# The gate's logits and counts are placed earlier among TensorE's matmuls of layer e

## The chip, the cores and the metric

The kernel runs on one core of one Trainium2 chip. The metric is the device time of one execution in microseconds (us). The engines are TensorE (PE; its weight loads are shown apart as PEld), VectorE (DVE), ScalarE (ACT), GpSimd (POOL) and SyncE (SP), which issues most DMAs. Each works through its own instructions in order; semaphores tie them together.

## What is computed

x has 64 graphs of 128 nodes with 128 features. First a graph network of three layers with a fixed 128 x 128 weighting (the square of `adj`), then a mixture of eight experts, each with a residual and after a layer normalisation:

```python
x = x + gnn(layernorm(x))     # a = adj * adj
    # h = relu(a @ (x @ W1)); h = relu(a @ (h @ W2)); a @ (h @ W3)
x = x + ffn(layernorm(x))
    # logits = x @ gate_w + gate_b; probs = softmax(logits); idx = argmax
    # pos = running count of tokens per expert - 1; kept = pos < C
    # y = (relu(x @ w1[idx] + b1) @ w2[idx] + b2) * prob * kept
```

A token's place among those of its expert (`pos`) needs the counts of all tokens before it.

## The kernel before

Four graphs make a group (512 tokens); there are 16 groups, and `step(i)` of each engine (i from 0 to 15) works on group i's layers d, e and f, on the first layers (a, b, c) of group i + 1, and on the gate of group i - 1. Everything is written out by hand: each engine's `step` lists its work in the order in which the engine does it. A second phase, the experts, follows the 16 steps.

In TensorE's step the parts are: `layer_d` (four chunks of six split matmuls; split means three matmuls of high and low parts, lines 892, 893 and 896), `layer_f` of the group before, `layer_a`, `layer_b` of the next group, `gate_t` (transposes of xn2, line 1004), `layer_e` in four chunks of three split matmuls into one bank (bank5), `gate_logits` (line 1020), `gate_counts` (lines 1030, 1032 and 1035), `layer_c` (line 945) and `layer_e_turned` (transposes of u, line 981).

The gate of group g is a chain over the engines:

- DVE writes xn2 (line 677), PE transposes it (`gate_t`), ScalarE copies it from the bank to xn2_t (line 429).
- `gate_logits` waits for xn2_t and for the slot numbers of the group before; its four matmuls take xn2_t as weights.
- DVE's `route` (lines 694 to 714) starts from the logits. Its sixth instruction writes `chosen` (line 702), a one-hot mark of the expert; two more end the softmax.
- `gate_counts` waits for `chosen`; its five small bfloat16 matmuls count tokens.
- DVE's `slot_of` (lines 720 to 726) turns the counts into slot numbers, POOL scatters the tokens' rows by them (line 373), and SP loads `taken` for the experts from there once the scatters have landed.

On DVE the order of a step is: residual of the group before (line 654, after `layer_f`), its statistics, low parts of d and a (lines 633 and 576), xn2, the first normalisation of group i + 2, the statistics of group i + 3 (they end in ve, line 602), `route`, `slot_of`, then low parts of c and e. In steps 13 and 14 there is no group i + 3, and in step 14 none i + 2 either.

On ScalarE u_t (line 466) follows the end of `layer_e`, and `layer_e_turned` on PE waits for it. On POOL a step is: the power of the second normalisation (line 380), the power of the first (line 346), the scatter.

Of the kernel before, what the change touches and what calls it, by code (L numbers as in the profile page):

```python
# [46 lines left out]
def adj_gnn_moe_kernel(nc, x, adj, gnn_w1, gnn_w2, gnn_w3, gate_w, gate_b, w1, b1, w2, b2, out):  # L47
# [9 lines left out]
    J1, J2 = H1 // P, H2 // P  # L57
# [25 lines left out]
    with ctx:  # L83
# [803 lines left out]
        def _(pe):  # L887
            mm = nc.tensor.matmul

            def split(ps, stat_h, stat_l, mov_h, mov_l, start, stop, low_wait=None):  # L890

                mm(ps, stat_h, mov_h, start=start, stop=False)  # L892
                mm(ps, stat_l, mov_h, start=False, stop=False)  # L893
                if low_wait:
                    low_wait()
                return mm(ps, stat_h, mov_l, start=False, stop=stop)  # L896
# [15 lines left out]
            def layer_a(g):  # L912


                if g > 0:
                    pe.wait_ge(xn_set, GB * g + GB)
                for j in range(GB):
                    if g == 0:
                        pe.wait_ge(xn_set, j + 1)
                    op = mm(ps_a[:, j * P:(j + 1) * P], xn[:, j, :], at_f[:, :], start=True, stop=True)  # L920
                op.then_inc(a_done, 1)
# [15 lines left out]
            def layer_c(g, chunks=range(J1)):  # L937

                if 0 in chunks and g > 0:
                    pe.wait_ge(h1_set, 2 * g + 2)  # L940
                for c in chunks:
                    for j in range(GB):
                        if g == 0 and c == 0 and j % 2 == 0:
                            pe.wait_ge(h1_set, j // 2 + 1)
                        op = mm(ps_b[c][:, j * P:(j + 1) * P], h1[:, j, c * P:(c + 1) * P], at_f[:, :],  # L945
                                start=True, stop=True)
                    op.then_inc(c_done, 1)

            def layer_d(g, k, halves=range(J1)):


                if k >= 2:
                    pe.wait_ge(h2_l_set, J2 * g + k - 1)
                for c in halves:
                    if k == 0:
                        pe.wait_ge(ah_h_set, J1 * g + c + 1)
                    cols = slice(k * P, (k + 1) * P)
                    lw = (lambda: pe.wait_ge(ah_l_set, J1 * g + c + 1)) if k == 0 else None
                    op = split(ps_d[k % 2][:, :], gw2_h[:, c, cols], gw2_l[:, c, cols], ah_h[:, c, :], ah_l[:, c, :],
                               c == 0, c == J1 - 1, lw)  # L960
                if J1 - 1 in halves:
                    op.then_inc(d_done, 1)

            def layer_e(g, chunks):

                if g == 0 and 0 in chunks:

                    pe.wait_ge(w_high, 2 + J1)
                    pe.wait_ge(w_low, 2 + J1)
                for k in chunks:  # L970
                    pe.wait_ge(h2_l_set, J2 * g + k + 1)
                    op = split(ps_e[:, :], gw3_h[:, k, :], gw3_l[:, k, :], h2_h[:, k, :], h2_l[:, k, :],
                               k == 0, k == J2 - 1)
                if J2 - 1 in chunks:
                    op.then_inc(e_done, 1)
# [8 lines left out]
            def layer_f(g):  # L984


                if g > 0:
                    pe.wait_ge(x1_set, g)
                pe.wait_ge(u_h_set, g + 1)
                split(ps_f[:, :], at_h[:, :], at_l[:, :], u_h[:, :], u_l[:, :], True, True,  # L990
                      lambda: pe.wait_ge(u_l_set, g + 1)).then_inc(f_done, 1)

            def gate_t(g, last=False):

                if not last:
                    pe.wait_ge(xn2_set, GB * g + GB)

                    pe.wait_ge(ax_h_set, g + 3)
                    pe.wait_ge(ax_l_set, g + 3)
                for j in range(GB):  # L1000

                    if last:
                        pe.wait_ge(xn2_set, GB * g + j + 1)
                    op = nc.tensor.transpose(ps_a[:, j * P:(j + 1) * P], xn2[:, j, :], ident[:, :])
                op.then_inc(t_done, 1)

            def gate_logits(g):
                pe.wait_ge(xn2_t_set, g + 1)
                if g == 0:

                    pe.wait_ge(b1_set, 1)
                    pe.wait_ge(consts, 9)

                if g > 0:
                    pe.wait_ge(slot_set, g)
                if g == NG - BACK:

                    mm(ps_base, ones[:, :], chosen[g % 2][:, GB, :], start=True, stop=True)
                for j in range(GB):
                    op = mm(ps_logit[:, j, :], xn2_t[:, j * P:(j + 1) * P], gate_sb[:, :], start=True, stop=True)  # L1020
                op.then_inc(logit_done, 1)

            def gate_counts(g):


                first_back = g == NG - BACK
                c = chosen[g % 2]
                flat = ps_s[:, GB * E:2 * GB * E]
                pe.wait_ge(chosen_set, g + 1)
                mm(flat, before[:, :], c[:, 0:GB, :].rearrange("p g e -> p (g e)"), start=True, stop=False)  # L1030
                for d in range(1, GB):
                    op = mm(flat[:, d * E:], ones[:, :], c[:, 0:GB - d, :].rearrange("p g e -> p (g e)"),
                            start=False, stop=first_back and d == GB - 1)
                if not first_back:
                    op = mm(ps_count, ones[:, :], c[:, GB, :].unsqueeze(1).to_broadcast([P, GB, E]),
                            start=False, stop=True)
                op.then_inc(count_done, 1)

            def transposes(n):
                pe.wait_ge(xe_set, n + 1)  # L1040
                for t in range(TILES[n]):
                    op = nc.tensor.transpose(ps_t[:, t * P:(t + 1) * P], xe[:, t, :], ident[:, :])
                op.then_inc(xt_done, 1)

            def hidden(n, piece):
                e, _, at, nt = list(spans(n))[piece]
                c = slice(at * P, (at + nt) * P)
                if n < HEADS:
                    pe.wait_ge(w1_h_set, e + 1)
                    pe.wait_ge(w1_l_set, e + 1)  # L1050
                pe.wait_ge(xe_h_set, n + 1)
                for k in range(FC):
                    cols = slice(k * P, (k + 1) * P)
                    if piece > 0:

                        pe.wait_ge(hid_set, FC * (pieces_before(n) + piece - 1) + k + 1)
                    split(ps_h[k][:, c], w1_h[:, e, cols], w1_l[:, e, cols], xe_h[:, c], xe_l[:, c], True, True,
                          (lambda: pe.wait_ge(xe_l_set, n + 1)) if k == 0 else None).then_inc(hid_done, 1)
# [34 lines left out]
            def step(i):  # L1093
                first, last = i == 0, i == NG - 1
                layer_d(i, 0, range(1))
                if not first:
                    layer_f(i - 1)
                layer_d(i, 0, range(1, J1))
                layer_d(i, 1)
                if not first and not last:  # L1100
                    layer_a(i + 1)
                layer_d(i, 2)
                layer_d(i, 3)
                if last:
                    layer_e(i, range(2))
                    gate_t(i - 1, last)
                    layer_e(i, range(2, 3))
                    pe.wait_ge(xn2_t_set, i)
                    transposes(0)
                    gate_logits(i - 1)  # L1110
                    layer_e(i, range(3, J2))
                    hidden(0, 0)
                    layer_e_turned(i)
                    gate_counts(i - 1)
                else:
                    layer_b(i + 1, range(GB // 2))
                    if not first:
                        gate_t(i - 1)
                    layer_b(i + 1, range(GB // 2, GB))
                    layer_e(i, range(1))  # L1120
                    if not first:
                        gate_logits(i - 1)
                    layer_e(i, range(1, J2))
                    if not first:
                        gate_counts(i - 1)
                    layer_c(i + 1, range(J1 - 1))
                    layer_e_turned(i)
                    layer_c(i + 1, range(J1 - 1, J1))
# [53 lines left out]
```

## Time and profile before

| what | value |
|---|---|
| median of three runs | 409.31 us (408.34 to 410.35) |
| the profiled execution | 408.34 us, of which its span is 406.6 us |
| PE busy | 386.2 us, 95% |
| DVE busy | 323.2 us, 79% |
| ACT busy | 212.8 us, 52% |
| POOL busy | 191.6 us, 47% |

The page's times come from the profiled execution. Its span runs from the first to the last instruction. Step i is named by its number in `step(i)`; step 7, for one, has its transposes of u at 131.32 us. Starts and lengths in a timeline are in us from the span's start; an end is the sum of both. An engine's busy share is a mean over the 16 steps and the experts' phase.

### The profile page before, as it was taken

The page shows a single profiled execution, that of the slowest core. Times are in us where ns is not written, and L with a number is a line of the kernel's source. Part 1 is how long each engine was busy: PE and PEld are TensorE (multiplying, and loading weights), DVE is VectorE, ACT ScalarE, POOL GpSimd, SP SyncE. Part 2 cuts the span into 40 slices and gives each one's busy share as a digit, 9 for nine tenths or more (in the row PEclk, how much of TensorE's full clock was granted, in tenths as well). Part 3 has the DMA queues.
Part 4 walks back from the last instruction along what each step waited for, and adds up shares of the span by engine and source line. Part 5 has one row for each costly group of instructions (what it writes and reads, how often), then busy time and mean ns, then how long its engine had stood idle before and what let it go on. Part 6 is the DMA issues. An engine that isn't in the chain of part 4 may idle for free. (4 is left out here: it accounts for less than half of the span.)

```text
span 406.6 us, 7395 instructions
## 1 busy us (share of the span) xinstructions
PE 386.2 (95%) x2596; PEld 345.9 (85%) x2596; DVE 323.2 (79%) x1083; ACT 212.8 (52%) x424; POOL 191.6 (47%) x191
## 2 busy tenths in 40 slices
PE   7999999999999999999999999999999999999930
PEld 6888888888888888888888878998989898989930
DVE  5689888988988988988987777786877877786770
ACT  3544544644644644544544435556666666666630
POOL 2211542442442442452451440457787565487774
PEclk9999999999999999999999999999999999999995
DMA  7970254333333323311301206105312132311000
GB/s 220 343 251 27 83 165 118 102 102 112 112 91 111 114 88 112 104 42 57 98 11 53 66 14 158 36 10 149 93 47 65 32 80 60 81 46 53 4 21 32
DMA packets 50196, 36.23 MB, mean 89 GB/s; under 512 B 4644, under 2 KB 44554, under 8 KB 50160
## 3 DMA queue, kind: packets, MB, share of 16 engines
q1 hardware_dynamic: 39216, 25.98, 21.7%
q0 software_dynamic: 4608, 6.64, 5.1%
q10 hardware_dynamic: 6336, 3.15, 2.7%
q8 instruction: 20, 0.33, 0.4%
q14 instruction: 16, 0.13, 0.1%
HBM read 19.52 MB, written 19.17 MB: 95 GB/s over the span
## 5 line engine op out<-in xcount | busy, mean ns | idle before, releaser
L413 POOL DMA_INDIRECT out<-y,res_row x80 | 91.2, 1140 | 36.7 <-issue 28.7
L373 POOL DMA_INDIRECT slots<-row,slot_no x64 | 64.8, 1013 | 74.8 <-DVE slot_no L726 56.4
L505 ACT ACTIVATE hid<-bank,b_t 128x512 f32<-128x512 f32 (+1 forms) x100 | 56.8, 607 | 44.1 <-PE bank L896 43.7
L1072 PE MATMUL bank<-w_sb,hid 128*128 128x128 f32 x640 | 75.3, 275 | 0.0
L1072 PEld LDWEIGHTS bank<-w_sb,hid 128*128 128x128 f32 x640 | 73.3, 192 | 0.0
L462 ACT ACTIVATE h_h<-bank 128x512 fp32r<-128x512 f32 x64 | 38.3, 598 | 57.2 <-PE bank L896 57.2
L892 PE MATMUL bank<-ah_h,gw_h 128*128 128x512 f32 x128 | 53.1, 415 | 0.3 <-DVE h_l L633 0.3
L346 POOL TENSOR_TENSOR rstd<-ve,minus_half 128x4 f32<-128x4 f32 x16 | 16.5, 1033 | 77.3 <-DVE ve L602 77.3
L896 PE MATMUL bank<-ah_l,gw_h 128*128 128x512 f32 x128 | 50.4, 394 | 0.0
L893 PE MATMUL bank<-ah_h,gw_l 128*128 128x512 f32 x128 | 50.3, 393 | 0.0
L633 DVE SCALAR_TENSOR_TENSOR h_l<-bank,h_h 128x512 fp32r<-128x512 f32 x64 | 43.7, 683 | 2.7 <-ACT h_h L462 2.2
L892 PE MATMUL bank<-xe_h,w_h 128*128 128x512 f32 (+1 forms) x100 | 36.8, 368 | 0.0
L896 PE MATMUL bank<-xe_l,w_h 128*128 128x512 f32 (+1 forms) x100 | 35.0, 350 | 0.0
L893 PE MATMUL bank<-xe_h,w_l 128*128 128x512 f32 (+1 forms) x100 | 34.9, 349 | 0.0
L945 PE MATMUL bank<-at_f,h 128*128 128x128 f32 x256 | 34.8, 280 | 0.0
L576 DVE TENSOR_TENSOR xe_l<-bank,xe_h 128x512 fp32r<-128x512 f32 (+1 forms) x21 | 13.9, 664 | 26.0 <-ACT xe_h L429 26.0
L945 PEld LDWEIGHTS bank<-at_f,h 128*128 128x128 f32 x256 | 31.1, 192 | 0.1
L892 PEld LDWEIGHTS bank<-ah_h,gw_h 128*128 128x128 f32 x128 | 24.2, 189 | 5.3 <-DVE h_l L633 1.2
L896 PEld LDWEIGHTS bank<-ah_l,gw_h 128*128 128x128 f32 x128 | 24.0, 188 | 5.5
L576 DVE TENSOR_TENSOR ah_l<-bank,ah_h 128x512 fp32r<-128x512 f32 x32 | 22.1, 692 | 7.7 <-ACT ah_h L429 6.6
L893 PEld LDWEIGHTS bank<-ah_h,gw_l 128*128 128x128 f32 x128 | 24.2, 189 | 4.0
L514 ACT ACTIVATE y<-y_bias,taken 128x128 f32<-128x128 f32 x80 | 25.5, 396 | 3.8 <-DVE y_bias L795 3.8
(120 smaller groups left out, 834.9 us busy)
## 6 DMA issues: line engine op xcount, KB each, us to landing
slots<-no_row SPq DMA_DIRECT2D x4, 1320.0 KB, 8.6
row<-in_x SPq DMA_DIRECT2D x16, 256.0 KB, 3.0
out<-row SPq DMA_DIRECT2D x16, 256.0 KB, 3.3
taken<-slots SPq DMA_DIRECT2D x15, 264.0 KB, 3.0
xin<-in_x ACTq DMA_DIRECT2D x12, 256.0 KB, 3.0
w_in<-in_L_ffn_w SPq DMA_DIRECT2D x8, 256.0 KB, 4.4
w_sb<-in_L_ffn_w SPq DMA_DIRECT2D x8, 256.0 KB, 4.7
taken<-slots SPq DMA_DIRECT2D x10, 132.0 KB, 3.1
```

The costliest lines, as they stand in the source:

```text
L373: nc.gpsimd.indirect_dma_start(out=slots, out_offset=bass.IndirectOffsetOnAxis(slot_no[g % 2][:, j:j + 1], 0), in_=row[g % 2][:, j, :], in ...
L413: nc.gpsimd.indirect_dma_start(out=out_rows, out_offset=bass.IndirectOffsetOnAxis(res_row[n % YR][:, t:t + 1], 0), in_=y[n % YR][:, t, :], ...
L462: nc.scalar.activation(h2_h[:, k, :], ps_d[k % 2][:, :], ACT.Relu).then_inc(h2_h_set, 1)
L505: nc.scalar.activation(hid[:, k, cols], ps_h[k][:, cols], ACT.Relu, bias=b1_t[:, e * FC + k:e * FC + k + 1]).then_inc(hid_set, 1)
L514: op = nc.scalar.activation(y[n % YR][:, t, :], y_bias[n % 2][:, t, :], ACT.Copy, scale=r[:, t, ROW_PROB:ROW_PROB + 1])
L576: v.tensor_tensor(dst, full, high.bitcast(F32), ALU.subtract).then_inc(done, 1)
L633: v.scalar_tensor_tensor(h2_l[:, k, :], ps_d[k % 2][:, :], 0.0, h2_h[:, k, :].bitcast(F32), ALU.max, ALU.subtract).then_inc(h2_l_set, 1)
L892: mm(ps, stat_h, mov_h, start=start, stop=False)
L893: mm(ps, stat_l, mov_h, start=False, stop=False)
L896: return mm(ps, stat_h, mov_l, start=False, stop=stop)
L945: op = mm(ps_b[c][:, j * P:(j + 1) * P], h1[:, j, c * P:(c + 1) * P], at_f[:, :], start=True, stop=True)
L1072: op = mm(ps_y[n % 2][:, t * P:(t + 1) * P], hid[:, k, t * P:(t + 1) * P], w2_sb[:, e, k, :], start=k == 0 and t == 0, stop=k == FC - 1 an ...
```

## The change

TensorE's order within a step is changed, for the steps that are not the last. The logits of the group before are placed ahead of all of layer e (they were after its first chunk), and the counts after the second chunk of layer e (they were after the fourth).

```diff
                     layer_b(i + 1, range(GB // 2, GB))
-                    layer_e(i, range(1))
                     if not first:
                         gate_logits(i - 1)
-                    layer_e(i, range(1, J2))
+                    layer_e(i, range(J2 // 2))
                     if not first:
                         gate_counts(i - 1)
+                    layer_e(i, range(J2 // 2, J2))
                     layer_c(i + 1, range(J1 - 1))
                     layer_e_turned(i)
```

J2 is 4. No other engine's order changes. Since step 0 has no gate, its order stays too; steps 1 to 14 change.

TensorE around the logits in step 2, before (bank2 holds layer b, bank5 layer e, bank7 the gate; the matmuls ahead of the first row are layer b's):

```order
L933 MATMUL bank2<-gw1_h,ax_l 128x256
L892 MATMUL bank5<-h2_h,gw3_h 128x512 [waits h2_l_set]
L893 MATMUL bank5<-h2_h,gw3_l 128x512
L896 MATMUL bank5<-h2_l,gw3_h 128x512
L1020 MATMUL bank7<-gate_sb,xn2_t 128x8 [waits slot_set,xn2_t_set]
L1020 MATMUL bank7<-gate_sb,xn2_t 128x8 x3
```

The same place after the change:

```order
L933 MATMUL bank2<-gw1_h,ax_l 128x256
L1020 MATMUL bank7<-gate_sb,xn2_t 128x8 [waits slot_set,xn2_t_set]
L1020 MATMUL bank7<-gate_sb,xn2_t 128x8 x3
L892 MATMUL bank5<-h2_h,gw3_h 128x512 [waits h2_l_set]
L893 MATMUL bank5<-h2_h,gw3_l 128x512
L896 MATMUL bank5<-h2_l,gw3_h 128x512
```

The first chunk of layer e now stands behind the logits' wait for xn2_t.

TensorE from the last chunk of layer e to the transposes of u (L981), before (bank1 is layer c):

```order
L892 MATMUL bank5<-h2_h,gw3_h 128x512 [waits h2_l_set]
L893 MATMUL bank5<-h2_h,gw3_l 128x512
L896 MATMUL bank5<-h2_l,gw3_h 128x512
L1030 MATMUL bank7<-chosen1,before 128x32 [waits chosen_set]
L1032 MATMUL bank7<-chosen1,ones 128x24
L1032 MATMUL bank7<-chosen1,ones 128x16
L1032 MATMUL bank7<-chosen1,ones 128x8
L1035 MATMUL bank7<-chosen1,ones 128x32
L945 MATMUL bank1<-at_f,h1 128x128 [waits h1_set]
L945 MATMUL bank1<-at_f,h1 128x128 x3
L981 MATMUL bank5<-ident,u_t 128x128 [waits u_t_set]
```

The counts after the change, with the third chunk of layer e behind them:

```order
L1030 MATMUL bank7<-chosen1,before 128x32 [waits chosen_set]
L1032 MATMUL bank7<-chosen1,ones 128x24
L1032 MATMUL bank7<-chosen1,ones 128x16
L1032 MATMUL bank7<-chosen1,ones 128x8
L1035 MATMUL bank7<-chosen1,ones 128x32
L892 MATMUL bank5<-h2_h,gw3_h 128x512 [waits h2_l_set]
L893 MATMUL bank5<-h2_h,gw3_l 128x512
L896 MATMUL bank5<-h2_l,gw3_h 128x512
```

The third and fourth chunks of layer e have moved behind the counts' wait for `chosen`; layer c follows the fourth chunk directly.

## Rows read from the trace of the kernel before

**Rows 1.** The page's busy times: us, share of the span, instructions.
```profile
PE 386.2 (95%) x2596; PEld 345.9 (85%) x2596; DVE 323.2 (79%) x1083; ACT 212.8 (52%) x424; POOL 191.6 (47%) x191
```

**Rows 2.** The page's granted TensorE clock in 40 slices, tenths of full speed.
```profile
PEclk9999999999999999999999999999999999999995
```

**Rows 3.** Timeline, step 7, PE and PEld: start, length, engine, line, operation, idle before.
```profile
126.55 0.39 PE L892 MATMUL bank<-h_h,gw_h 128*128 128x512 f32 x1
...
127.01 1.09 PEld L1020 LDWEIGHTS bank<-gate_sb,xn_t 128*128 128x128 f32 x8
127.23 0.95 PE L1020 MATMUL bank<-gate_sb,xn_t 128*128 128x8 f32 x8
...
128.01 0.19 PEld L892 LDWEIGHTS bank<-h_h,gw_h 128*128 128x128 f32 x1
128.04 0.48 PE L892 MATMUL bank<-h_h,gw_h 128*128 128x512 f32 x1
...
129.29 0.39 PE L896 MATMUL bank<-h_l,gw_h 128*128 128x512 f32 x1
...
130.21 0.10 PEld L1030 LDWEIGHTS bank<-chosen,before 128*128 128x128 bf16 x1 [0.27 <-issue]
...
131.32 0.60 PE L981 MATMUL bank<-ident,u_t 128*128 128x128 f32 x4
```

**Rows 4.** Timeline, step 7, ACT and DVE: xn2_t, the statistics' end, the routing.
```profile
126.09 0.59 ACT L429 ACTIVATE xn_t<-bank 128x512 f32<-128x512 f32 x1
...
127.93 0.17 DVE L602 TENSOR_SCALAR ve<-mv 128x4 f32<-128x4 f32 x1
...
128.22 0.19 DVE L694 TENSOR_TENSOR logit<-bank,gate_bb 128x32 f32<-128x32 f32 x1
...
129.35 0.19 DVE L702 TENSOR_TENSOR chosen<-cand,top_cand 128x32 bf16<-128x32 f32 x1
```

**Rows 5.** Timeline, step 2, DVE: the statistics' end and the routing's start.
```profile
52.75 0.17 DVE L602 TENSOR_SCALAR ve<-mv 128x4 f32<-128x4 f32 x1
...
52.86 0.19 DVE L694 TENSOR_TENSOR logit<-bank,gate_bb 128x32 f32<-128x32 f32 x1
```

**Rows 6.** Timeline, step 15: waits of DVE and PE, and what follows them.
```profile
246.93 1.12 DVE L774 TENSOR_SCALAR xe<-taken 128x128 f32<-128x128 f32 x4 [0.42 <-DMA taken<-slots]
...
248.16 0.42 PEld L1042 LDWEIGHTS bank<-ident,xe 128*128 128x128 f32 x4 [0.94 <-ACT xn_t L429]
...
252.12 0.10 PEld L1030 LDWEIGHTS bank<-chosen,before 128*128 128x128 bf16 x1
...
252.33 0.36 PE L892 MATMUL bank<-xe_h,w_h 128*128 128x256 f32 x1
...
253.52 0.69 DVE L576 TENSOR_TENSOR u_l<-bank,u_h 128x512 fp32r<-128x512 f32 x1 [0.35 <-ACT u_h L429]
...
254.26 0.19 PEld L896 LDWEIGHTS bank<-u_l,at_h 128*128 128x128 f32 x1 [0.24 <-DVE u_l L576]
```

**Rows 7.** Timeline, step 0, PE: last matmul of layer e, transposes of u.
```profile
24.72 0.39 PE L896 MATMUL bank<-h_l,gw_h 128*128 128x512 f32 x1
...
25.84 0.60 PE L981 MATMUL bank<-ident,u_t 128*128 128x128 f32 x4
```

**Rows 8.** Timeline, step 8: end of layer f on PE, residual on DVE.
```profile
133.83 0.39 PE L896 MATMUL bank<-u_l,at_h 128*128 128x512 f32 x1
...
134.32 0.69 DVE L654 TENSOR_TENSOR row<-row,bank 128x512 f32<-128x512 f32 x1
```

**Rows 9.** Waits of the whole run: who for whom, total us, times, longest.
```profile
DVE logit L694 <- PE bank L1020: 5.7, 3, 2.1
...
DVE xn L677 <- POOL row L380: 0.7, 1, 0.7
```

**Rows 10.** Timeline, step 14, DVE: the routing's start.
```profile
233.78 0.19 DVE L694 TENSOR_TENSOR logit<-bank,gate_bb 128x32 f32<-128x32 f32 x1 [2.00 <-PE bank L1020]
```

## The prediction

> **What bounds the kernel now.** I read the page's busy times first, then the timeline of one step of the graph loop engine by engine, then who waits for whom. TensorE (PE) is busy 386.2 of 406.6 us and VectorE (DVE) 323.2 [rows 1]. Those are means over two phases; the change lies in the graph loop alone, so what counts is one of its steps. I use step 7 (the transposes of u at 131.32). In it PE goes from matmul to matmul: e chunk 0 at 126.55, the logits at 127.23, e chunk 1 at 128.04, and from there to the counts at 130.21 [rows 3]. So PE bounds the loop: whatever makes PE wait inside a step lengthens it, unless later work of the same step was going to wait anyway.
>
> Beside PE runs a second chain that is nearly as long. DVE starts a step's routing only when the statistics of a later group (ve, 127.93 to 128.10) are done; its first routing instruction starts at 128.22 and `chosen` is written by 129.35 + 0.19 = 129.54 [rows 4]. That DVE waits for PE at the routing's start in only three places in the whole run [rows 9] says that in most steps it arrives there as late as PE's logits do. And this DVE chain begins with the residual at 134.32, which follows the last layer-f matmul (133.83 + 0.39 = 134.22) by 0.10 us [rows 8]: it is tied to PE's place early in the step and can't be moved up by delaying PE later in the step.
>
> Two covers matter. The logits need xn2_t, which ScalarE finishes at 126.09 + 0.59 = 126.68 [rows 4]; their weight load stands at 127.01 [rows 3], 0.33 late enough, because e chunk 0 (126.55 to 127.23) runs in between. The counts need `chosen` at 129.54; their load stands at 130.21, 0.67 after it, because three e chunks run from 128.04 on.
>
> **The change part by part.** No instruction is added or taken away, and only PE's order moves. In 14 steps (1 to 14) the logits go ahead of e chunk 0 and the counts go ahead of chunks 2 and 3. Step 0 has no gate and step 15 its own branch, so both keep their order.
>
> *Logits ahead of chunk 0.* They could now start where chunk 0 did, 126.55, but xn2_t is there at 126.68. How quickly PE wakes: u_l ends at 253.52 + 0.69 = 254.21 and the load that waits for it starts at 254.26, 0.05 later [rows 6]; after a change of kind of operand the matmul follows its load by 0.03 (128.01, 128.04) [rows 3]. So the logits start at about 126.76 in place of 127.23, with a wait of 0.21. Behind them on PE stand all four e chunks. By itself this costs 0.21 a step.
>
> *When `chosen` comes.* The logits end 0.47 sooner, but DVE is not there: after ve starts at 127.93, the next instruction can start 0.11 later, as the same pair shows in step 2 (52.75, 52.86) [rows 5]. So the routing starts at 128.04 in place of 128.22, only 0.18 sooner. From its start to `chosen` it takes 129.54 - 128.22 = 1.32, so `chosen` is there at 129.36.
>
> *When PE comes to the counts.* Logits to the next chunk take 128.04 - 127.23 = 0.81. From the first matmul of a chunk that follows gate work to the start of the sixth matmul is 129.29 - 128.04 = 1.25, and one matmul takes (127.23 - 126.55) / 3 = 0.23 [rows 3]. PE is ready for the counts at 126.76 + 0.81 + 1.25 + 0.23 = 129.05, and they can load at 129.36 + 0.05 = 129.41: a wait of 0.36 on top. Queued behind it are chunks 2 and 3, both halves of layer c, the transposes of u (for which ScalarE and then DVE wait) and the next step.
>
> *The rest of the step.* After a wait the counts' load came at 252.12 and the next split matmul at 252.33 [rows 6], with four small matmuls between; a fifth costs some 0.02 (estimate). So chunk 2 starts at 129.41 + 0.23 = 129.64, and the last matmul of chunk 3 at 129.64 + 1.25 = 130.89. From there to the transposes of u without counts in between is the case of step 0: 25.84 - 24.72 = 1.12 [rows 7]. They start at 132.01, against 131.32 before: **0.69 us a step**. The work after them is the same, each piece of it fed by PE, and the next step's DVE chain starts from its layer f, so the delay passes on whole.
>
> *Sum.* Steps 1 to 12: 12 x 0.69 = 8.3. In steps 13 and 14 DVE has no statistics of a later group to make and waits for the logits, 2.00 us in step 14 (233.78) [rows 10]; there the routing starts as much earlier as the logits do, 0.47 in place of 0.18, so a step loses 0.69 - 0.29 = 0.40: together 0.8. One piece comes back: with the counts earlier the slot numbers of a group, and so its scatter and the first load of `taken`, come earlier against PE. In step 15 DVE waits 0.42 us for that load (246.93) and PE, after it, idles 0.94 ahead of the transposes (248.16) [rows 6]; I take 0.4 off. Sum: 8.3 + 0.8 - 0.4 = 8.7. The profiled execution took 408.34 us (span 406.6, the rest around it), the fastest of three; their median is 409.31. 408.34 + 8.7 = 417.0; I add half of that 0.97 for the median: **417.5**.
>
> *Bounds.* The 0.69 could be as small as 0.45 (no restart cost after the counts, 0.11, and DVE starting and waking 0.13 sooner than I take) and as large as 0.87 (the routing does not start earlier at all, + 0.18). That is 6.3 to 12.2 over 14 steps: 414 to 421.
>
> Does PE hide the restart? Ahead of the logits the load stands 0.22 before its matmul (127.01, 127.23), but the load of e chunk 1 only 0.03 before (128.01, 128.04), and from there to the start of the sixth matmul it takes 1.25, where five at 0.23 would be 1.14 [rows 3]: changing over costs 0.11. The Trainium skill (TensorE: Matmul & The Clock Gate, section "Step-by-step: what each phase is for") says that PE pulls weight loads ahead of matmuls in flight, into a background buffer; by that the load of chunk 2 would be hidden behind the counts, 14 x 0.11 = 1.5 less, and the time 416.0. The row speaks against it at this place.
>
> **The rivals.**
> *The routing keeps pace.* If DVE reached the routing sooner once PE stretches the step, only the logits' wait and the changeover would stay: chunk 2 at 129.05 + 0.23 = 129.28, transposes at 131.65, 0.33 a step, 14 x 0.33 - 0.4 = 4.2: 413.0 with the same half microsecond. Against it: the residual follows layer f by 0.10 [rows 8], so there is no slack at the chain's start to give back. It decides if `chosen` comes by 129.0.
>
> *No loss: earlier slot numbers shorten DVE's chain.* The counts come some 0.8 us sooner, the scatters on POOL's queue end sooner, POOL's power for the second normalisation, queued behind them, comes sooner, and with it DVE's xn2, the routing and ScalarE's xn2_t. If that took 0.7 us off the chain, both waits would vanish and moving the counts would cost nothing: 408.3 - 0.4 + 0.5 = 408.4, the same as before. It decides from 0.36 us on for the counts. Against it: DVE waits for that power once in the whole run, 0.7 us [rows 9]; elsewhere something else is last, so an earlier power releases nothing.
>
> *The clock.* PE's granted clock is 9 tenths or more in every slice but the last, where PE has no work [rows 2], although PE idled 0.94 us at a time in step 15 [rows 6]. Two more waits of 0.2 to 0.4 us in a step are shorter than that. If the clock did fall to its lower level (1.2 in place of 2.4 GHz) for as little as one step in fourteen, that step's 15 us of matmuls would take up to twice as long: 417.5 + 15 = 432. The Trainium skill (same page, section "A second HAM failure mode: psum-queue depth-cycling") tells of a kernel in which short idle moments between groups of matmuls made the clock swing; the page's clock row shows none of it here.
>
> **How the numbers follow.** The forecast, 417.5 with 414 to 421, 0.82; the routing keeps pace, 413.0, 0.09; no loss, 408.4, 0.05; the clock, 432, 0.02; 0.02 for a gain by anything I don't see. The range should leave out no more than 0.2: from 413.0, so that the second case is in, to 421. About 0.5% (2 us) is what a measurement of this kernel can tell from no change. Slower by more: 0.82 + 0.09 + 0.02 = 0.93; within: 0.05; faster: 0.02.
>
> **What would show it.** In the profile after: PE (its weight load) waits at the logits on xn2_t's write, about 0.2 us, and at the counts on `chosen`, about 0.35, fourteen times each and less at the counts in steps 13 and 14; the step from one u transpose to the next grows from 15.1 to about 15.8 us; DVE's routing starts right behind ve; step 15's wait for `taken` is gone; the phase of the experts keeps its length and the clock its level. It is wrong if the logits' wait is there but the counts' is not (413), if steps keep 15.1 us (408.4), or if DVE, and not PE, shows new idle time between the residual and the routing.

## The result and the profile after

The changed kernel takes 415.33 us (median; 415.07 to 416.16), the kernel before 409.01 beside it (408.34 to 410.35): 1.0153 times as long, interval 1.014 to 1.0168, or 6.3 us more. The forecast was 417.5 us (413.0 to 421.0) and slower. Direction and mechanism came out. Some terms of the sum did not, and the time was forecast 2.2 us too large.

The page after, busy times and granted TensorE clock, to set beside [rows 1, 2]:

```profile
PE 392.4 (95%) x2596; PEld 347.4 (84%) x2596; DVE 320.2 (77%) x1083; ACT 213.0 (51%) x424; POOL 191.7 (46%) x191
...
PEclk9999999999999999999999999999999999999975
```

The clock row has not changed but for the last two slices, where PE's work ends. PE's share is 95% as before, and its busy time is 392.4 us in place of 386.2 although no instruction was added: the busy time does not tell that PE now waits twice in a step, since a matmul's modelled end reaches over a short wait. The waits tell it (the whole run after: who waited for whom, total us, times, longest):

```profile
PEld bank L1030 <- DVE chosen L702: 6.8, 14, 0.5
...
DVE logit L694 <- PE bank L1020: 4.9, 3, 2.1
...
PEld bank L1020 <- ACT xn_t L429: 3.3, 14, 0.2
...
DVE xn L677 <- POOL row L380: 0.5, 1, 0.5
PEld bank L1042 <- ACT xn_t L429: 0.4, 1, 0.4
```

Two rows of PE's loads are new, each fourteen times: the logits' load waits for xn2_t, 3.3 / 14 = 0.24 us, and the counts' load for `chosen`. The rows of [rows 9] have kept their three times and one, but this list does not name every short wait. In step 7 before, the routing started 0.99 after the logits' first matmul (127.23, 128.22) and 0.29 after ve (127.93); in steps 1 to 12 it always started 0.99 to 1.00 after that matmul. So before the change DVE came to the routing a little ahead of the logits (by about 0.2, an estimate from 0.29 and the 0.08 below) and waited for them. After it, the routing starts 0.08 after ve and 1.28 after the logits' first matmul: now DVE is the late one. The last row was 0.94 in [rows 6].

The residual with which step 7 begins on DVE, before:

```profile
119.22 0.69 DVE L654 TENSOR_TENSOR row<-row,bank 128x512 f32<-128x512 f32 x1
```

The timeline of step 7 after (start, length, engine, line), to set beside this and [rows 3, 4, 8]:

```profile
122.79 0.69 DVE L654 TENSOR_TENSOR row<-row,bank 128x512 f32<-128x512 f32 x1
...
129.97 0.28 PE L933 MATMUL bank<-gw_h,ax_l 128*128 128x256 f32 x1
130.28 0.97 PEld L1020 LDWEIGHTS bank<-gate_sb,xn_t 128*128 128x128 f32 x8 [0.23 <-ACT xn_t L429]
130.28 1.06 PE L1020 MATMUL bank<-gate_sb,xn_t 128*128 128x8 f32 x8
...
131.19 0.48 PE L892 MATMUL bank<-h_h,gw_h 128*128 128x512 f32 x1
...
131.48 0.17 DVE L602 TENSOR_SCALAR ve<-mv 128x4 f32<-128x4 f32 x1
...
131.56 0.19 DVE L694 TENSOR_TENSOR logit<-bank,gate_bb 128x32 f32<-128x32 f32 x1
...
132.44 0.40 PE L896 MATMUL bank<-h_l,gw_h 128*128 128x512 f32 x1
...
132.67 0.19 DVE L702 TENSOR_TENSOR chosen<-cand,top_cand 128x32 bf16<-128x32 f32 x1
...
132.91 0.10 PEld L1030 LDWEIGHTS bank<-chosen,before 128*128 128x128 bf16 x1 [0.51 <-DVE chosen L702]
...
133.05 0.48 PE L892 MATMUL bank<-h_h,gw_h 128*128 128x512 f32 x1
...
134.29 0.40 PE L896 MATMUL bank<-h_l,gw_h 128*128 128x512 f32 x1
...
135.42 0.60 PE L981 MATMUL bank<-ident,u_t 128*128 128x128 f32 x4
...
137.92 0.39 PE L896 MATMUL bank<-u_l,at_h 128*128 128x512 f32 x1
...
138.42 0.69 DVE L654 TENSOR_TENSOR row<-row,bank 128x512 f32<-128x512 f32 x1
```

To be seen: the routing starts right behind ve (131.48, 131.56), not at the logits' end. `chosen` is written at 132.67 + 0.19 = 132.86, and the counts' load follows 0.05 later. The last matmul of chunk 1 has taken its 0.23 by 132.67 (its modelled record reaches to 132.84), so PE's own loss there is 132.91 - 132.67 = 0.24. The 0.51 in brackets is the load path's idle time; 0.27 of it stood there before without any wait [rows 3]. The next residual still starts 0.50 after layer f's last matmul does (137.92, 138.42), 0.49 in [rows 8]. From the residual to ve DVE takes 131.48 - 122.79 = 8.69, before 127.93 - 119.22 = 8.71: its chain hangs on layer f as before and has kept its length.

A step, from one u transpose to the next, took 131.32 - 116.22 = 15.10 in step 7 before, and on the mean of steps 2 to 12 15.07. After, again on PE's timeline:

```profile
119.81 0.60 PE L981 MATMUL bank<-ident,u_t 128*128 128x128 f32 x4
...
135.42 0.60 PE L981 MATMUL bank<-ident,u_t 128*128 128x128 f32 x4
```

That is 15.61, and 15.62 on the mean. Summed: steps 1 to 12 lose 0.54 each on the mean (6.5), steps 13 and 14 lose 0.35 each (0.7), and step 15, its wait for `taken` gone, takes 14.36 in place of 14.89 (-0.5): 6.7 us. The two profiled executions themselves (416.26 and 408.34 us) lie 7.9 apart. Of the rest, 0.3 is in the start and 0.9 in the experts' phase (155.8 in place of 154.8 us from the last u transpose to the end), where the order is the same. The kernels below took 155.0 to 155.9 us there, and executions of the changed kernel itself lie between 414.98 and 416.26 us, so I take that 0.9 for spread from one execution to the next.

### The profile page after: what moved, and what is told of

Its sections match the earlier page's. It is cut to its first block and busy times, and to the rows that moved or that the text cites. A ratio compares the mean times of both kernels' runs of the same rounds, so it can differ in the third digit from the quotient of the medians.

```text
span 414.5 us, 7395 instructions
## 1 busy us (share of the span) xinstructions
PE 392.4 (95%) x2596; PEld 347.4 (84%) x2596; DVE 320.2 (77%) x1083; ACT 213.0 (51%) x424; POOL 191.7 (46%) x191
## 5 line engine op out<-in xcount | busy, mean ns | idle before, releaser
L945 PE MATMUL bank<-at_f,h 128*128 128x128 f32 x256 | 33.6, 275 | 0.0
L945 PEld LDWEIGHTS bank<-at_f,h 128*128 128x128 f32 x256 | 32.2, 192 | 1.2
L380 POOL TENSOR_TENSOR row<-ve,minus_half 128x4 f32<-128x4 f32 x16 | 16.7, 1046 | 33.4 <-DVE ve L670 33.4
L892 PE MATMUL bank<-h_h,gw_h 128*128 128x512 f32 x64 | 27.7, 434 | 0.0
```

The source lines that it names most:

```text
L380: nc.gpsimd.tensor_tensor(row[g % 2][:, :, ROW_RSTD], ve2[:, :], minus_half[:, :], ALU.pow).then_inc(rstd2_set, 1)
```

## The experiments

The theory: PE waits once for xn2_t; the counts then wait for DVE, whose chain from layer f to `chosen` keeps its length; only waits cost. The rivals: the two moves cost independently, or the places among layer e's matmuls cost by themselves. Each ratio is to the kernel before, run beside it (medians of 408.3 to 408.9 us).

**Logits alone.**

```diff
                     if not first:
                         gate_logits(i - 1)
-                    layer_e(i, range(J2 // 2))
+                    layer_e(i, range(J2))
                     if not first:
                         gate_counts(i - 1)
-                    layer_e(i, range(J2 // 2, J2))
```

> Only the logits are moved ahead of layer e; the counts stay after its fourth chunk. Theory (TensorE waits twice, and the second wait is DVE's lateness): in the changed kernel the logits' place costs, from the last matmul of layer b (129.97) to chunk 1 (131.98), 2.01 us against 1.61 before (126.43 to 128.04), of which 0.23 is the wait for xn2_t; with the counts late no second wait. 14 x 0.40 = 5.6: 414.6 us, steps of 15.47 us. Rival (each wait costs its own length, 0.23 and 0.5): 14 x 0.23 = 3.2: 412.2 us.

Measured: 413.16 us, 1.0096 (1.0065 to 1.0126). Steps took 15.37 and 15.40 in turn, 0.31 more than before; neither 0.40 nor 0.23. Its timeline, step 7:

```profile
129.26 0.97 PEld L1020 LDWEIGHTS bank<-gate_sb,xn_t 128*128 128x128 f32 x8 [0.23 <-ACT xn_t L429]
129.26 1.06 PE L1020 MATMUL bank<-gate_sb,xn_t 128*128 128x8 f32 x8
...
130.18 0.48 PE L892 MATMUL bank<-h_h,gw_h 128*128 128x512 f32 x1
...
133.02 0.10 PEld L1030 LDWEIGHTS bank<-chosen,before 128*128 128x128 bf16 x1 [0.27 <-issue]
```

The counts wait for nothing (0.27, as before). The logits take 130.18 - 129.26 = 0.92 up to the next matmul, where unhindered they took 0.81 [rows 3]: since their first load waits, none of it is done behind the matmul before. That it is the wait and not the place shows further below, in the version with both covers: at the same place, without the wait, they take 0.81 again (127.25 to 128.06). So the logits cost a step some 0.21 of wait and this 0.10, together 0.31. The expected 0.40 was worked out up to chunk 1's start, which after the change lies behind the changeover from the logits to layer e (0.11), and before the change lies ahead of it; the two stretches were not alike.

**Counts alone.**

```diff
                     layer_e(i, range(1))
                     if not first:
                         gate_logits(i - 1)
-                    layer_e(i, range(1, J2))
+                    layer_e(i, range(1, J2 // 2))
                     if not first:
                         gate_counts(i - 1)
+                    layer_e(i, range(J2 // 2, J2))
```

> Only the counts are moved, to behind the second chunk of layer e; the logits stay behind its first. Theory (the routing on DVE takes 1.32 us from the logits and cannot follow): chosen at 129.54 in the frame of step 7 of the kernel before, counts' load 129.59, third chunk 129.73, transposes of u 2.37 later at 132.10 in place of 131.32: 0.78 a step, 14 x 0.78 - 0.5 = 10.4: 419.4 us, slower than the full change although half as much is moved. Rival (the two moves add up to the change's 6.3, the logits taking 3 to 5.6): 0.7 to 3 us: 410 to 412 us.

Measured: 419.23 us, 1.0244 (1.0212 to 1.0275), with steps of 15.84. Half the change is slower than the whole. Its timeline, step 7:

```profile
132.97 0.48 PE L892 MATMUL bank<-h_h,gw_h 128*128 128x512 f32 x1
...
133.15 0.19 DVE L694 TENSOR_TENSOR logit<-bank,gate_bb 128x32 f32<-128x32 f32 x1
...
134.27 0.19 DVE L702 TENSOR_TENSOR chosen<-cand,top_cand 128x32 bf16<-128x32 f32 x1
...
134.52 0.10 PEld L1030 LDWEIGHTS bank<-chosen,before 128*128 128x128 bf16 x1 [1.04 <-DVE chosen L702]
```

Only chunk 1 lies between logits and counts, while the routing takes 1.31 (133.15 to 134.46); of the load's 1.04, again 0.27 is no wait, and 0.77 is what a step loses. The rival of two independent moves falls: moving the logits as well makes a step 0.22 shorter (15.62 for 15.84), although by itself it costs 0.31. In both versions PE waits in the end for `chosen`, and with the earlier logits the routing starts 0.08 after ve (131.48, 131.56) in place of 0.28 (132.87, 133.15).

**The routing ahead of the statistics on DVE,** in the changed kernel:

```diff
-                if i + 3 < NG:
-                    ln1_stats(i + 3)
                 if last:
                     norm(0)
                     xe_low(0)
                 if not first:
                     route(i - 1)
+                if i + 3 < NG:
+                    ln1_stats(i + 3)
```

> The changed kernel, and on DVE the routing of group i - 1 goes ahead of the statistics of group i + 3 (they follow it). Theory (the counts wait because DVE comes late to the routing): the routing starts when the logits end, 0.29 sooner, chosen with it, and the wait ahead of the counts falls from 0.5 to about 0.2 or less; a step is 0.24 shorter in steps 1 to 12: 415.3 - 2.9 = 412.4 us. Rival (the counts wait because the logits themselves came late, DVE follows them anyway): 415.3 us, the same.

Measured: 414.87 us, 1.0143 (1.0113 to 1.0173): a miss, nearer to the rival's number. But the steps took 15.45, not 15.62, except for step 9 with 16.97. POOL's timeline there:

```profile
148.18 1.01 POOL L346 TENSOR_TENSOR rstd<-ve,minus_half 128x4 f32<-128x4 f32 x1 [7.26 <-DVE ve L602]
152.45 1.04 POOL L373 DMA_INDIRECT slots<-row,slot_no  x1 [3.27 <-issue]
...
157.33 1.07 POOL L380 TENSOR_TENSOR row<-ve,minus_half 128x4 f32<-128x4 f32 x1
```

In step 8 POOL's order is power, drain, scatter. The power waits for ve, which now comes after the routing; the gap behind it, in which the drain stands, is 3.27; so the scatter ended at 157.32, the next power started only then, and xn2 waited 1.73 us for it. The step gain was 0.17 and not 0.24, because logits that were held up release the routing 1.09 after their first matmul in place of 0.99.

**The same with the drain ahead of that power:**

```diff
-                if i + 3 < NG:
-                    power1(i + 3)
                 if i in (8, 12):
                     nc.gpsimd.drain()
+                if i + 3 < NG:
+                    power1(i + 3)
```

> As the kernel with the routing ahead of the statistics (e3), and on POOL the drain of steps 8 and 12 goes ahead of the power of the first normalisation instead of behind it. Theory (e3 shortened its steps from 15.62 to 15.45 us, and lost 1.5 us again in step 9 alone, since its statistics come later, the power that waits for them too, and in step 8 the drain and the scatter stood behind that power, so that POOL's next power came late to DVE): with the drain hidden ahead of the power, step 9 takes 15.45 too: 414.9 - 1.5 = 413.4 us. Rival (step 9 is long for another reason): 414.9 us.

Measured: 413.70 us, 1.0125 (1.0109 to 1.0141); step 9 takes 15.47 like the others. So DVE's place for the routing is worth 0.16 a step. Of the third experiment's miss (414.87 for 412.4 us), 1.2 us was the drain behind the power; most of the rest is the smaller gain in each step.

**The transposes of xn2 ahead of layer b,** in the changed kernel (on ScalarE likewise the copy to xn2_t ahead of both copies of layer b):

```diff
-                    layer_b(i + 1, range(GB // 2))
                     if not first:
                         gate_t(i - 1)
-                    layer_b(i + 1, range(GB // 2, GB))
+                    layer_b(i + 1, range(GB))
```

> The changed kernel, and the transposes of xn2 go ahead of both halves of layer b (on TensorE, and ScalarE's copy to xn2_t ahead of both of its copies of layer b), so xn2_t is there 0.8 us sooner and the logits need not wait. Theory (what sets the step is DVE's chain from layer f through the statistics to chosen): the wait ahead of the logits goes, the wait ahead of the counts grows by as much, steps 1 to 12 stay at 15.62 us: 415.0 us. Rival (the two waits add up): 14 x 0.23 = 3.2 less, 412.1 us.

Measured: 414.62 us, 1.0137 (1.0107 to 1.0166). Its waits (lines are two lower here, L1028 are the counts) and its steps 6 and 7:

```profile
PEld bank L1028 <- DVE chosen L700: 10.3, 14, 0.8
```

```profile
119.91 0.60 PE L979 MATMUL bank<-ident,u_t 128*128 128x128 f32 x4
...
135.53 0.60 PE L979 MATMUL bank<-ident,u_t 128*128 128x128 f32 x4
```

The logits' wait has left the list, and the counts' has grown from 6.8 to 10.3, by 0.25 a time. The step is 15.62 as in the changed kernel. Taking one wait away only handed it to the next. In steps 13 and 14, where DVE follows the logits, the step did fall, to 15.16 from 15.44.

**Both covers at once** (the last three edits together):

> The changed order of TensorE's gate work, with both covers given back elsewhere: the transposes of xn2 ahead of both halves of layer b, the routing ahead of the statistics on DVE, and the drain ahead of the power on POOL. Theory (each of the two waits has its own cause, and only with both taken away does the time come back): logits start at once, the routing follows them or DVE's last low part, 0.46 us sooner than in the changed kernel, the wait ahead of the counts is 0.1 or less; steps of 15.2 us: 415.3 - 12 x 0.45 - 2 x 0.45 = 409.0 us, within 1.5 us of the kernel before. Rival (the place of the counts among layer e's matmuls costs by itself, by the changes of operand kind): the 0.24 us a step that the second move cost stay, 412 us or more.

Measured: 409.27 us, 1.003 (1.0014 to 1.0046), steps of 15.15. Its timeline, step 7:

```profile
127.25 0.95 PE L1018 MATMUL bank<-gate_sb,xn_t 128*128 128x8 f32 x8
...
128.06 0.48 PE L890 MATMUL bank<-h_h,gw_h 128*128 128x512 f32 x1
...
128.24 0.19 DVE L692 TENSOR_TENSOR logit<-bank,gate_bb 128x32 f32<-128x32 f32 x1
...
129.60 0.10 PEld L1028 LDWEIGHTS bank<-chosen,before 128*128 128x128 bf16 x1 [0.34 <-DVE chosen L700]
```

0.34 - 0.27 = 0.07 of wait is left, and 0.08 a step. With the same TensorE order around layer e as the changed kernel, nearly all the time is back, so the places in themselves cost next to nothing.

**The kernel before, counts one chunk earlier:**

```diff
                     layer_e(i, range(1))
                     if not first:
                         gate_logits(i - 1)
-                    layer_e(i, range(1, J2))
+                    layer_e(i, range(1, J2 - 1))
                     if not first:
                         gate_counts(i - 1)
+                    layer_e(i, range(J2 - 1, J2))
```

> The kernel before with the counts one chunk earlier: behind the third chunk of layer e in place of the fourth; the logits as before, behind the first. Theory (only the wait costs): chosen at 129.54 in step 7 of the kernel before, counts' load 129.59 against 129.52 for TensorE alone, a wait of 0.07; fourth chunk at 129.73, transposes of u at 131.40 in place of 131.32: 12 x 0.08, less 0.4 in step 15: 409.5 us, the same as before. Rival (counts among layer e's matmuls cost by themselves, 0.24 a step as the second move did): 409.0 + 3.4 = 412.4 us.

Measured: 409.57 us, 1.0026 (1.0015 to 1.0037), steps of 15.15: the expected 0.08 a step. The kernel before stands at the edge: its counts can be moved by a little less than one chunk (0.69) before they wait.

**Both covers, counts behind the third chunk:**

```diff
-                    layer_e(i, range(J2 // 2))
+                    layer_e(i, range(J2 - 1))
                     if not first:
                         gate_counts(i - 1)
-                    layer_e(i, range(J2 // 2, J2))
+                    layer_e(i, range(J2 - 1, J2))
```

> The kernel with both covers (e6), and the counts behind the third chunk of layer e in place of the second. Theory (waits alone cost): chosen is 0.05 late for the counts in e6, so with one more chunk of 0.69 in between no wait is left, and steps take the 15.07 us of the kernel before; the slot numbers still come sooner than before, so step 15 keeps its gain of 0.5: 0.5 less than the kernel before, 408.1 us, hardly to be told from it. Rival (the order costs something besides the waits): 409.3 us as e6, steps of 15.15.

Measured: 408.04 us, 0.9993 (0.9984 to 1.0002): not to be told from the kernel before. Its waits of PE's loads, and its steps 6 and 7:

```profile
PEld bank L1028 <- issue: 3.8, 14, 0.3
```

```profile
116.25 0.60 PE L979 MATMUL bank<-ident,u_t 128*128 128x128 f32 x4
131.32 0.61 PE L979 MATMUL bank<-ident,u_t 128*128 128x128 f32 x4
```

The gate's waits are gone and the step is 15.07, as before. Step 15 gained 0.14 and not the expected 0.5 (14.75 against 14.89), as DVE still waits 0.27 us for `taken` there, 0.42 before [rows 6]. So no version here beats the kernel before: without waits, an earlier gate brings PE nothing.

## Why the prediction came out as it did, step by step

- *The logits wait for xn2_t, 0.21.* The wait is right: 0.24 on the load, fourteen times. Missing in the term was the 0.10 that a held-up group of logits loses, its first load no longer being done ahead.
- *DVE is not there when the logits come.* Right: `chosen` followed ve, and taking the logits' wait away changed no step in which DVE makes statistics. ve to the routing took 0.08 in place of 0.11. The reading of [rows 9] behind it was too strong, since before the change DVE was there about 0.2 ahead of the logits; the sum went by ve and did not use that.
- *Counts wait on top, 0.36.* The cause is right, the size 0.24: PE arrived 0.10 later than worked out, for the reason above. This does not change the sum, since `chosen` sets it.
- *From the counts' load to chunk 2, 0.23.* This is the mis-sized term: it was taken from step 15 (0.21 with one small matmul fewer), and measured 133.05 - 132.91 = 0.14. The row of step 15 was misread: it names no wait, and its first matmul (252.22) starts 0.10 behind the load (252.12), where in step 7 load and matmul start together. Step 7 before already had 0.14 from the counts' load (130.21) to the next large matmul (130.35, rows below). The term makes 0.09 of the 0.14 by which the 0.69 was too large (0.55 measured); 0.03 is ve to the routing, 0.02 the routing itself (1.30 for 1.32).
- *From there on, 1.25 and 1.12.* Right: 1.24 and 1.13. The delay passed on whole: residual and layer f kept their distance.
- *Steps 13 and 14, 0.40 each; step 15, 0.4 back.* 0.35 each and 0.5. The wait at the counts is smaller there, as forecast: 0.34 - 0.27 = 0.07.
- *Half a microsecond for the median.* Not borne out: the profiled execution after is 0.9 above the median, not below it. The sum of the losses: 8.7 forecast, 6.7 by the profile, 6.3 by the medians.
- *The rivals.* "The routing keeps pace" and "no loss" needed a DVE chain that shortens; from layer f's last matmul to the residual it is 0.50 and from there to ve 8.69, before 0.49 and 8.71, so it doesn't. The granted clock is 9 tenths or more in every slice in which PE works throughout, as before.

Two rows of the kernel before, for the mis-sized term (step 7 and step 15):

```profile
130.35 1.14 PE L945 MATMUL bank<-at_f,h 128*128 128x128 f32 x8
...
252.22 0.18 PE L1030 MATMUL bank<-chosen,before 128*128 128x32 bf16 x1
```

On the changeover, the Trainium skill (TensorE: Matmul & The Clock Gate, section "Step-by-step: what each phase is for") says that weight loads are pulled ahead of matmuls in flight. Behind a chunk of layer e the trace agrees, with the logits' first load 0.22 ahead of its matmul [rows 3]. After the logits it does not: chunk 0's load stands 0.02 before its matmul (131.17, 131.19). The rule's sum, 416.0, lay nearer to the result than the forecast, but for another reason than the rule gives, the 0.14 above.

## What to carry to other kernels

A consumer moved up in an in-order queue costs nothing only while the work left in front of it covers its producer, that is, while the producer still ends before the consumer's turn; here it ended 0.33 and 0.67 us before, and the move took one chunk (0.68) and two (1.38 us) of work away. When two waits lie on one queue, ask which producer is tied to what: the first wait may be hidden by the second, so that removing it alone brings little (415.3 to 414.6), while removing both brought 6 us. And half of a change can cost more than the whole (10.4 against 6.3).

## What was not expected of the hardware

A group of logits whose first weight load waits takes 0.91 us to the next matmul, against 0.81 where that load is done ahead. In step 8 of the third experiment POOL's drain left 3.27 us between power and scatter, enough to turn a later input of that power into a next step that was 1.5 us longer, on an engine that is busy less than half of the time. The same gap stands in step 8 of the kernel before (144.26 to 147.53), where the next step keeps its usual length.
